# Attention and gated MLP on eight cores: shorter first loads, split query-fold eviction, and zero matmuls before the first exp

## The chip, the cores and the metric

One Trainium2 chip; the program runs on 8 cores, each on its own sequence of 2048 tokens by 1024 features, with no exchange between them. The metric is device time in microseconds of the slowest core, median of 3 runs.

## What is computed

```
x = x + attention(layernorm(x)); x = x + mlp(layernorm(x))
attention: q = x Wq^T (8 heads of 256); latent = x Wkv^T (64 wide);
           k = latent Wk_up^T; v = latent Wv_up^T
           softmax(q k^T / 16) v, then Wo
mlp:       (silu(x Wg) * (x Wu)) Wd, int weights / 127, hidden 3072
layernorm: (x - mean) / sqrt(var + 1e-5) over the 1024 features
```

## The kernel before

Features lie on partitions, tokens on columns, in 4 blocks of 512 tokens. The key weights are multiplied into the query weights once per pair of heads (`fold_q`, into `wat`), so that scores are taken in the 64-wide latent space, two heads on the two halves of the partitions. A step is 128 keys against 512 queries of a head pair: two score matmuls into one of two PSUM tiles `PS`, an exp of 128x1024 on ScalarE, then value matmuls and sums. Before the first exp one chain is run in order: load of block 0, its mean, its mean square, centring, the latent (`kv`), its transpose, `fold_q(0)`, `queries(0)`, scores. The other three blocks' means, latents and transposes lie between the score pairs of the first head pair. Each engine runs its list in order, so what is placed earlier on TensorE delays what follows it. Loads with a cast go through one queue of GpSimd in the order in which they are issued.

Of the kernel before, what the change touches and what calls it, by code (L numbers as in the profile page):

```python
# [16 lines left out]
NCH = 8  # L17
# [25 lines left out]
def build_program():  # L43
# [1 line left out]

    x_d = nc.dram_tensor("x", [D, T], F32, kind="ExternalInput").ap()
    wq_d = nc.dram_tensor("wq", [H, 128, 2048], F32, kind="ExternalInput").ap()
    wkv_d = nc.dram_tensor("wkv", [128, 1024], F32, kind="ExternalInput").ap()
    wku_d = nc.dram_tensor("wku", [128, 1024], F32, kind="ExternalInput").ap()
    wvu_d = nc.dram_tensor("wvu", [128, 1024], F32, kind="ExternalInput").ap()  # L50
    wo_d = nc.dram_tensor("wo", [H, 128, 2048], F32, kind="ExternalInput").ap()
# [8 lines left out]
    xr = nc.alloc_sbuf_tensor("xr", [128, NTB * 4096], F32).ap()  # L60
    xr_bf = xr.bitcast(BF16)
    SQ1 = [xr_bf[:, i * 4096:(i + 1) * 4096] for i in range(2)]
    WKV = xr_bf[:, 8192:9216]
    WKU = xr_bf[:, 9216:10240]
    WVU = xr_bf[:, 10240:11264]
    WQ = [xr_bf[:, 16384 + h * 2048:16384 + (h + 1) * 2048] for h in range(H)]
# [49 lines left out]
    sem = nc.alloc_semaphore  # L116
    d_xb = [sem(f"d_xb{i}") for i in range(NTB)]
    d_xr = [sem(f"d_xr{i}") for i in range(NTB)]
    d_wkv, d_wku, d_wvu = sem("d_wkv"), sem("d_wku"), sem("d_wvu")
    d_wq = [sem(f"d_wq{p}") for p in range(NPAIR)]  # L120
    d_wo = [sem(f"d_wo{p}") for p in range(NPAIR)]
    d_wg = [sem(f"d_wg{i}") for i in range(NW)]
# [37 lines left out]
    with nc.Block() as block:  # L160

        @block.gpsimd
        def _(e):
            e.memset(att[:, 0:1024], 0.0).then_inc(g_zero, 1)
            for tb in range(NTB):
                e.dma_start(out=xh[:, tb * 4096:(tb + 1) * 4096].rearrange("p (c n) -> p c n", c=NCH),
                            in_=x_v[:, :, tb * 512:(tb + 1) * 512]).then_inc(d_xb[tb], 16)
                if tb == 0:
                    e.memset(avg, 1.0 / 1024.0).then_inc(g_init, 1)
                    e.memset(ident, 0.0).then_inc(g_init, 1)  # L170
                    e.wait_ge(g_init, 2)
                    e.affine_select(out=ident, in_=ident, compare_op=ALU.not_equal, fill=1.0, base=0,
                                    pattern=[[-1, 64]], channel_multiplier=1).then_inc(g_init, 1)
                    e.memset(ones, 1.0).then_inc(g_init, 1)
                    e.dma_start(out=WKV, in_=wkv_d).then_inc(d_wkv, 16)
                    e.dma_start(out=WKU, in_=wku_d).then_inc(d_wku, 16)
                    e.dma_start(out=WQ[0], in_=wq_d[0]).then_inc(d_wq[0], 16)
                    e.dma_start(out=WQ[1], in_=wq_d[1]).then_inc(d_wq[0], 16)
            for p in range(1, NPAIR):
                e.dma_start(out=WQ[2 * p], in_=wq_d[2 * p]).then_inc(d_wq[p], 16)  # L180
                e.dma_start(out=WQ[2 * p + 1], in_=wq_d[2 * p + 1]).then_inc(d_wq[p], 16)
            e.dma_start(out=WVU, in_=wvu_d).then_inc(d_wvu, 16)
            for p in range(NPAIR):
                e.dma_start(out=WO[2 * p], in_=wo_d[2 * p]).then_inc(d_wo[p], 16)
                e.dma_start(out=WO[2 * p + 1], in_=wo_d[2 * p + 1]).then_inc(d_wo[p], 16)

            def load_gate_up(c):
                e.dma_start(out=WG[c % NW], in_=wg_d[c]).then_inc(d_wg[c % NW], 16)
                e.dma_start(out=WU[c % NW], in_=wu_d[c]).then_inc(d_wu[c % NW], 16)

            def load_down(c):
                o = (c % NHALF) * 1024
                e.dma_start(out=WD[:, o:o + 1024], in_=wd_d[c]).then_inc(d_wd, 16)

            load_gate_up(0)
            load_gate_up(1)

            for n in range((NTB - 1) * NCH):
                tb, o = n // NCH, n % NCH
                e.wait_ge(v_wo, n + 1)  # L200
                e.wait_ge(p_qp, NPAIR * (tb + 1))
                e.tensor_copy(xh_at(o, tb), xr_at(o, tb)).then_inc(g_xb, 1)  # L202
                e.wait_ge(g_xb, n + 1)
                if tb > 0:
                    e.wait_ge(p_sq, NTB + tb)
                e.tensor_mul(SQ2[:, o * 512:(o + 1) * 512], xh_at(o, tb), xh_at(o, tb)).then_inc(g_sq, 1)

            e.wait_ge(p_qp, NU)
            load_gate_up(2)
            load_gate_up(3)  # L210

            e.wait_ge(p_wo, NTB * NCH)
            for c in range(NHALF):
                load_down(c)
            for n, (c, tb) in enumerate(FFN_UNITS):
                if tb == NTB - 1 and c + NW < NFC:
                    e.wait_ge(p_up, n + 1)
                    load_gate_up(c + NW)
                if n == FFN_HALF - 1:
                    e.wait_ge(p_down, NCH * NTB)  # L220
                    for c2 in range(NHALF, NFC):
                        load_down(c2)

        @block.sync
        def _(e):
            def load_residual(tb):
                e.dma_start(out=xr[:, tb * 4096:(tb + 1) * 4096].rearrange("p (c n) -> p c n", c=NCH),
                            in_=x_v[:, :, tb * 512:(tb + 1) * 512]).then_inc(d_xr[tb], 16)

            e.wait_ge(p_sq, NTB)  # L230
            load_residual(0)
            e.wait_ge(p_wat, NPAIR)
            load_residual(2)
            load_residual(3)
            e.wait_ge(p_msb, NPAIR)
            load_residual(1)
            for o in range(NCH - 1):
                e.wait_ge(v_down, NCH * NTB + NTB * (o + 1))
                e.dma_start(out=out_d[o * 128:(o + 1) * 128, :].rearrange("p (t n) -> p t n", t=NTB),
                            in_=xr.rearrange("p (t c n) -> p t c n", t=NTB, c=NCH)[:, :, o, :]).then_inc(d_out, 16)  # L240
            o = NCH - 1
            for tb in range(NTB):
                e.wait_ge(v_down, NCH * NTB + NTB * o + tb + 1)
                e.dma_start(out=out_d[o * 128:(o + 1) * 128, tb * 512:(tb + 1) * 512],
                            in_=xr_at(o, tb)).then_inc(d_out, 16)
            e.wait_ge(d_out, 16 * (NCH - 1 + NTB))

        @block.tensor
        def _(e):
# [18 lines left out]
            def first_mean(tb):  # L268
                e.wait_ge(d_xb[tb], 16)
                if tb == 0:  # L270
                    e.wait_ge(g_init, 4)
                else:
                    e.wait_ge(v_wat, 1)
                    e.wait_ge(v_kvt, tb)
                mean(tb, M0)

# [7 lines left out]

            def fold_q(p):

                e.wait_ge(d_wku, 16)
                e.wait_ge(d_wq[p], 32)
                for c in range(NCH):
                    for hd in (0, 1):  # L290
                        h = 2 * p + hd
                        for j in (0, 1):
# [1 line left out]
                                         WQ[h][:, j * 1024 + c * 128:j * 1024 + (c + 1) * 128],  # L294
                                         WKU[:, (h * 2 + j) * 64:(h * 2 + j + 1) * 64],
                                         start=(j == 0), stop=(j == 1))
                m.then_inc(p_wat, 1)

            def fold_o(p, hd):

# [12 lines left out]
            def kv(tb):  # L313

                e.wait_ge(d_wkv, 16)
                e.wait_ge(v_cent, tb + 1)
                if tb > 0:
                    e.wait_ge(a_msq, tb + 1)
                for c in range(NCH):
                    m = e.matmul(UV if tb == 0 else M0, WKV[:, c * 128:(c + 1) * 128], xh_at(c, tb),  # L320
                                 start=(c == 0), stop=(c == NCH - 1))
                m.then_inc(p_kv, 1)

            def kv_turn(tb):
# [6 lines left out]

            def queries(u, M, lo=0, hi=NCH):
                qb, p = u // NPAIR, u % NPAIR
                e.wait_ge(v_wat, p + 1)
                for c in range(lo, hi):
                    for hd in (0, 1):
                        o = p * 1024 + c * 128 + hd * 64
                        m = e.matmul(M[HALVES[hd], :], wat[:, o:o + 64], xh_at(c, qb),  # L338
                                     start=(c == 0), stop=(c == NCH - 1))
# [56 lines left out]
                    m.then_inc(p_wo, 1)  # L396

            e.wait_ge(g_zero, 1)
            for i in range(N_WARM):
                e.matmul(PS[0][:, 0:512], att[:, 0:128], att[:, 0:512], start=True, stop=True)  # L400
            first_mean(0)
            first_mean_sq(0)
            kv(0)
            kv_turn(0)
            e.wait_ge(v_var, 1)
            e.wait_ge(a_msq, 1)
            fold_q(0)
            queries(0, M1)

            def attend(u, g):  # L410

# [14 lines left out]
            for g in range(8):  # L426
# [10 lines left out]
                    e.wait_ge(v_var, NTB)  # L437
                    fold_q(1)
                if g == 7:
                    e.wait_ge(v_wat, 2)  # L440
                    queries(1, M0)


            for u in range(1, NPAIR):
                for g in range(8):
                    attend(u, g)
                    if u < 3:
# [2 lines left out]
                            e.wait_ge(v_msb, u - 1)  # L450
                            fold_q(u + 1)
                        if g in (4, 5):
                            e.wait_ge(v_wat, u + 2)
                            queries(u + 1, M0, (g - 4) * 4, (g - 3) * 4)
                        if g in (6, 7):
                            e.wait_ge(v_qp, u + 2)
# [195 lines left out]
        def _(e):  # L652
# [69 lines left out]
                e.tensor_copy(kvt[:, tb * 256:(tb + 1) * 256], M[:, 0:256]).then_inc(v_kvt, 1)  # L722

            def fold_q(p):
                e.wait_ge(p_wat, p + 1)
                e.tensor_copy(wat[:, p * 1024:(p + 1) * 1024], PM).then_inc(v_wat, 1)  # L726

            def fold_o(p):
                e.wait_ge(p_msb, p + 1)
# [55 lines left out]
            for tb in range(NTB):  # L785
# [3 lines left out]
                kv_turn(tb)  # L789
                if tb == 0:  # L790
                    fold_q(0)
                    queries(0, M1)
                else:
                    pair_sum(2 * tb - 2)
                    pair_sum(2 * tb - 1)
# [101 lines left out]
def _prep_inputs(L0_attn_x, L0_attn_Wq, L0_attn_Wkv_down, L0_attn_Wk_up,  # L897
# [12 lines left out]
    wq = np.ascontiguousarray(  # L910
        Wq.reshape(H, 2, 128, D).transpose(0, 2, 1, 3).reshape(H, 128, 2048))
    wkv = Wkv.T.reshape(NCH, 128, LR).transpose(1, 0, 2)
    wkv = np.ascontiguousarray(np.concatenate([wkv, wkv], axis=2).reshape(128, 1024))
    wku = np.ascontiguousarray(
        Wku.reshape(H, 2, 128, LR).transpose(2, 0, 1, 3).reshape(128, 1024))
    wvu = np.ascontiguousarray(
# [26 lines left out]
```

## Time and profile before

| what | value |
|---|---|
| time, median of 3 runs | 861.92 us (lowest 860.19) |
| the profiled execution, its time | 861.34 us |
| its span, slowest core (core 2) | 859.7 us |
| spans of the 8 cores | 855.4 to 859.7 us |
| TensorE matmul busy | 811.8 us (94%) |
| VectorE, ScalarE busy | 364.3 us (42%), 328.7 us (38%) |
| start of the first exp on ScalarE | 31.39 us |
| mean granted TensorE clock, 8 cores | 0.992 to 0.998 |

The span runs from the first to the last instruction of a core. A granted clock of 1.00 in a stretch is full speed, 0.50 half. Busy shares are averages over the whole span; what a stretch waits for is read from the timeline, where the bracket gives the idle time of the engine before an instruction and what ended it.

### The profile page before, as it was taken

The page shows a single profiled execution, that of the slowest core. Times are in us where ns is not written, and L with a number is a line of the kernel's source. Part 1 is how long each engine was busy: PE and PEld are TensorE (multiplying, and loading weights), DVE is VectorE, ACT ScalarE, POOL GpSimd, SP SyncE. Part 2 cuts the span into 40 slices and gives each one's busy share as a digit, 9 for nine tenths or more (in the row PEclk, how much of TensorE's full clock was granted, in tenths as well). Part 3 has the DMA queues.
Part 4 walks back from the last instruction along what each step waited for, and adds up shares of the span by engine and source line. Part 5 has one row for each costly group of instructions (what it writes and reads, how often), then busy time and mean ns, then how long its engine had stood idle before and what let it go on. Part 6 is the DMA issues. An engine that isn't in the chain of part 4 may idle for free.

```text
span 859.7 us, 14073 instructions; the slowest of 8 cores (855.4 to 859.7 us)
## 1 busy us (share of the span) xinstructions
PE 811.8 (94%) x4660; PEld 348.8 (41%) x4660; DVE 364.3 (42%) x450; ACT 328.7 (38%) x388; POOL 99.6 (12%) x152
## 2 busy tenths in 40 slices
PE   7788899998999898999999999999999999999998
PEld 3333333333333333444444444444444444444443
DVE  2476666777777876744211122222222111212222
ACT  1367788888888887323111110000111111110000
POOL 8000001220330133020100000000300000000000
PEclk9799999999999999999999999999999999999999
DMA  8999923000000003037523131000662231001223
GB/s 119 159 170 206 223 94 99 2 2 2 2 1 2 1 2 50 2 49 126 79 42 48 28 49 25 1 1 1 96 100 34 40 49 27 1 0 50 98 105 141
DMA packets 25763, 49.93 MB, mean 58 GB/s; under 512 B 1760, under 2 KB 5856, under 8 KB 25696
## 3 DMA queue, kind: packets, MB, share of 16 engines
q0 software_dynamic: 17264, 32.25, 24.5%
q1 hardware_dynamic: 8432, 16.78, 5.8%
q8 instruction: 43, 0.70, 0.3%
q14 instruction: 24, 0.20, 0.1%
HBM read 72.88 MB, written 8.39 MB: 95 GB/s over the span
## 4 chain that ended last, share of the span: by engine, by line
PE 80%; ACT 7%; issue 6%; DVE 3%; DMA 2%; POOL 0%; ACTq 0%; DVEq 0%; POOLq 0%
PE pm L571 19%; PE ps L525 13%; PE ps L530 13%; ACT att L605 7%; PE pu L525 6%; PE pu L530 6%; PE ps L351 6%; PE pu L366 5%; PE pm L393 3%; PE pm L338 3%; PE pu L383 2%; DMA xr<-wq 2%; PE pm L254 2%; DVE xh L667 1%; PE pm L306 1%
## 5 line engine op out<-in xcount | busy, mean ns | idle before, releaser
L605 ACT ACTIVATE att<-ps 128x1024 bf16<-128x1024 f32 x256 | 246.1, 1023 | 61.4 <-PE ps L351 59.8
L571 PE MATMUL pm<-hid,att 128*128 128x512 bf16 x768 | 166.1, 379 | 2.4 <-DVE hid L860 2.4
L632 ACT ACTIVATE kva<-ps 128x512 bf16<-128x512 f32 x64 | 38.1, 597 | 249.2 <-PE ps L525 249.2
L351 PE MATMUL ps<-att,kva 64*128 64x512 bf16 x512 | 93.2, 386 | 25.7 <-ACT att L605 21.5
L571 PEld LDWEIGHTS pm<-hid,att 128*128 128x128 bf16 x768 | 75.0, 98 | 93.5 <-issue 3.4
L860 DVE SCALAR_TENSOR_TENSOR hid<-ps,kva 128x512 bf16<-128x512 f32 x64 | 44.1, 691 | 159.9 <-PE ps L530 159.9
L892 DVE TENSOR_TENSOR xr<-pm,xr 128x512 f32<-128x512 f32 x64 | 44.3, 691 | 124.3 <-PE pm L571 124.3
L366 PE MATMUL pu<-att,kvt 128*64 128x512 bf16 x512 | 77.6, 393 | 0.2 <-ACT att L605 0.2
L351 PEld LDWEIGHTS ps<-att,kva 64*128 64x128 bf16 x512 | 27.0, 93 | 101.5 <-issue 100.5
L743 DVE TENSOR_TENSOR pr<-att 128x1024 bf16<-128x1024 bf16 x65 | 50.3, 775 | 29.9 <-ACT att L605 29.0
L525 PE MATMUL ps<-xh,wgu 128*128 128x512 bf16 x256 | 60.5, 379 | 0.0
L525 PE MATMUL ps<-xh,wat 128*128 128x512 bf16 x256 | 60.5, 379 | 0.0
L530 PE MATMUL ps<-xh,wat 128*128 128x512 bf16 x256 | 60.5, 379 | 0.0
L530 PE MATMUL ps<-xh,wgu 128*128 128x512 bf16 x256 | 60.5, 379 | 0.0
L860 DVE SCALAR_TENSOR_TENSOR hid<-pu,kva 128x512 bf16<-128x512 f32 x32 | 22.1, 691 | 86.7 <-PE pu L530 86.7
L765 DVE RECIPROCAL hid<-hid 128x256 f32<-128x256 f32 x32 | 54.2, 1728 | 2.9 <-DVE hid L756 2.8
L632 ACT ACTIVATE kva<-pu 128x512 bf16<-128x512 f32 x32 | 19.1, 597 | 90.4 <-PE pu L525 90.4
L202 POOL CAST xh<-xr 128x512 bf16<-128x512 f32 x24 | 20.6, 859 | 259.7 <-DVE xr L779 259.7
L338 PE MATMUL pm<-xh,wat 128*64 128x512 bf16 x256 | 36.4, 396 | 3.4 <-DVE wat L726 2.4
L530 PEld LDWEIGHTS ps<-xh,wgu 128*128 128x128 bf16 x256 | 25.1, 98 | 30.2
L530 PEld LDWEIGHTS ps<-xh,wat 128*128 128x128 bf16 x256 | 25.1, 98 | 30.2
L525 PEld LDWEIGHTS ps<-xh,wat 128*128 128x128 bf16 x256 | 24.9, 98 | 30.6 <-issue 0.8
(99 smaller groups left out, 717.7 us busy)
## 6 DMA issues: line engine op xcount, KB each, us to landing
xr<-x SPq DMA_DIRECT2D x4, 2048.0 KB, 17.9
out<-xr SPq DMA_DIRECT2D x7, 1024.0 KB, 4.5
att<-wd POOLq DMA_DIRECT2D x24, 256.0 KB, 12.6
xh<-x POOLq DMA_DIRECT2D x4, 1024.0 KB, 26.3
xr<-wq POOLq DMA_DIRECT2D x8, 512.0 KB, 42.6
hid<-wo POOLq DMA_DIRECT2D x8, 512.0 KB, 68.4
wgu<-wg POOLq DMA_DIRECT2D x12, 256.0 KB, 4.9
wgu<-wu POOLq DMA_DIRECT2D x12, 256.0 KB, 5.6
```

The costliest lines, as they stand in the source:

```text
L338: m = e.matmul(M[HALVES[hd], :], wat[:, o:o + 64], xh_at(c, qb), start=(c == 0), stop=(c == NCH - 1))
L351: m = e.matmul(PS[s % 2][:, hd * 512:(hd + 1) * 512], kva[hd * 64:hd * 64 + 64, kc * 128:(kc + 1) * 128], QP[u % 2][hd * 64:hd * 64 + 64, ...
L366: m = e.matmul(UV[hd * 64:hd * 64 + 64, :], kvt[:, kc * 64:(kc + 1) * 64], PT[s % NP][:, hd * 512:(hd + 1) * 512], start=(kc == 0), stop=( ...
L525: m = e.matmul(G, WG[c % NW][:, k * 128:(k + 1) * 128], xh_at(k, tb), start=(k == 0), stop=(k == NCH - 1))
L530: m = e.matmul(U, WU[c % NW][:, k * 128:(k + 1) * 128], xh_at(k, tb), start=(k == 0), stop=(k == NCH - 1))
L571: m = e.matmul((M0, M1)[i % 2], WD[:, c * 1024 + o * 128:c * 1024 + (o + 1) * 128], hid_at(c, tb), start=(c == 0), stop=(c == NHALF - 1))
L605: e.activation(PT[s % NP], PS[s % 2], AF.Exp, scale=SC_ATTN).then_inc(a_exp, 1)
L632: e.activation(SILU[n % 4], GU[n % 3][0], AF.Silu, scale=INV127).then_inc(a_silu, 1)
L743: e.tensor_add(PR[n % NR], PT[2 * n % NP], PT[(2 * n + 1) % NP]).then_inc(v_pr, 1)
L765: e.reciprocal(RDEN[:, at], DEN[:, at]).then_inc(v_rden, 1)
L860: e.scalar_tensor_tensor(out=hid_at(c, tb), in0=GU[n % 3][1], scalar=INV127 * INV127, in1=SILU[n % 4], op0=ALU.mult, op1=ALU.mult).then_in ...
L892: e.tensor_add(xr_at(o, tb), (M0, M1)[i % 2], xr_at(o, tb)).then_inc(v_down, 1)
```

## The change

The latent weights are loaded once (128x512) and not twice side by side; `kv` makes the two copies of the latent by two 64-column matmuls into the two halves of the partitions. Of the key weights, the quarter that head pair 0 needs is loaded ahead, the rest after all four blocks of x. `fold_q` signals after each half of its output, and VectorE evicts the halves one by one; `queries` waits for the half that it reads. `queries(0)` writes into `PS[1]` instead of `M1`. `keep_busy(n)` multiplies n tiles of zeros of 512 columns into `PS[0]`, at five places ahead of the first scores; the warm-up of 40 such matmuls was there before and reads another zeroed tile now.

```diff
{CORE}
```

## Rows read from the trace of the kernel before

**Rows 1.** Windows, core 2: stretch, length, busy (count) per engine, clock, DMA share, GB/s.
```profile
25.00:30.00 5.00, 3.63 (x16) 1.47 (x16) 1.12 (x2) 0.00 (x0) 0.00 (x0) 0.50 1.17 173
```

**Rows 2.** Timeline, core 2: start, duration (us), engine, line, operation; idle before and releaser.
```profile
23.43 1.09 PE L293 MATMUL pm<-xr 128*128 128x64 bf16 x32 [0.57 <-DMA xr<-wq]
...
24.63 1.22 DVE L726 CAST wat<-pm 128x1024 bf16<-128x1024 f32 x1 [1.24 <-PE pm L293]
...
26.00 3.63 PE L338 MATMUL pm<-xh,wat 128*64 128x512 bf16 x16 [1.48 <-DVE wat L726]
...
30.68 1.03 PE L351 MATMUL ps<-att,kva 64*128 64x512 bf16 x4 [1.06 <-DVE att L736]
...
31.65 3.53 PE L254 MATMUL pm<-xh,avg 128*64 128x512 bf16 x16
...
35.36 0.69 DVE L675 CAST mb<-pm 128x512 bf16<-128x512 f32 x1 [3.26 <-PE pm L254]
```

**Rows 3.** Timeline, core 2: the second head pair's queries.
```profile
67.38 1.92 PE L338 MATMUL pm<-xh,wat 128*64 128x512 bf16 x16 [0.94 <-DVE wat L726]
```

More of the change, by code:

```diff
@@ L47, in build_program @@
     wq_d = nc.dram_tensor("wq", [H, 128, 2048], F32, kind="ExternalInput").ap()
-    wkv_d = nc.dram_tensor("wkv", [128, 1024], F32, kind="ExternalInput").ap()
+    wkv_d = nc.dram_tensor("wkv", [128, 512], F32, kind="ExternalInput").ap()
     wku_d = nc.dram_tensor("wku", [128, 1024], F32, kind="ExternalInput").ap()
@@ L62, in build_program @@
     SQ1 = [xr_bf[:, i * 4096:(i + 1) * 4096] for i in range(2)]
-    WKV = xr_bf[:, 8192:9216]
+    WKV = xr_bf[:, 8192:8704]
     WKU = xr_bf[:, 9216:10240]
@@ L118, in build_program @@
     d_xr = [sem(f"d_xr{i}") for i in range(NTB)]
-    d_wkv, d_wku, d_wvu = sem("d_wkv"), sem("d_wku"), sem("d_wvu")
+    d_wkv, d_wku, d_wku_rest, d_wvu = sem("d_wkv"), sem("d_wku"), sem("d_wku_rest"), sem("d_wvu")
     d_wq = [sem(f"d_wq{p}") for p in range(NPAIR)]
@@ L163, in _ @@
         def _(e):
-            e.memset(att[:, 0:1024], 0.0).then_inc(g_zero, 1)
+            e.memset(PT[NP - 1], 0.0).then_inc(g_zero, 1)
             for tb in range(NTB):
@@ L175, in _ @@
                     e.dma_start(out=WKV, in_=wkv_d).then_inc(d_wkv, 16)
-                    e.dma_start(out=WKU, in_=wku_d).then_inc(d_wku, 16)
+                    e.dma_start(out=WKU[:, 0:256], in_=wku_d[:, 0:256]).then_inc(d_wku, 16)
                     e.dma_start(out=WQ[0], in_=wq_d[0]).then_inc(d_wq[0], 16)
                     e.dma_start(out=WQ[1], in_=wq_d[1]).then_inc(d_wq[0], 16)
+            e.dma_start(out=WKU[:, 256:1024], in_=wku_d[:, 256:1024]).then_inc(d_wku_rest, 16)
             for p in range(1, NPAIR):
@@ L231, in _ @@
             load_residual(0)
-            e.wait_ge(p_wat, NPAIR)
+            e.wait_ge(p_wat, 2 * NPAIR)
             load_residual(2)
@@ L272, in first_mean @@
                 else:
-                    e.wait_ge(v_wat, 1)
+                    e.wait_ge(v_wat, 2)
                     e.wait_ge(v_kvt, tb)
@@ L285, in fold_q @@
             def fold_q(p):
-                e.wait_ge(d_wku, 16)
+                e.wait_ge(d_wku if p == 0 else d_wku_rest, 16)
                 e.wait_ge(d_wq[p], 32)
@@ L296, in fold_q @@
                                          start=(j == 0), stop=(j == 1))
-                m.then_inc(p_wat, 1)
+                    if c % 4 == 3:
+                        m.then_inc(p_wat, 1)
             def fold_o(p, hd):
@@ L318, in kv @@
                     e.wait_ge(a_msq, tb + 1)
+                M = UV if tb == 0 else M0
                 for c in range(NCH):
-                    m = e.matmul(UV if tb == 0 else M0, WKV[:, c * 128:(c + 1) * 128], xh_at(c, tb),
-                                 start=(c == 0), stop=(c == NCH - 1))
+                    for half in (slice(0, 64), slice(64, 128)):
+                        m = e.matmul(M[half, :], WKV[:, c * 64:(c + 1) * 64], xh_at(c, tb),
+                                     start=(c == 0), stop=(c == NCH - 1))
                 m.then_inc(p_kv, 1)
@@ L333, in queries @@
                 qb, p = u // NPAIR, u % NPAIR
-                e.wait_ge(v_wat, p + 1)
                 for c in range(lo, hi):
+                    e.wait_ge(v_wat, 2 * p + c // 4 + 1)
                     for hd in (0, 1):
@@ L398, in _, with keep_busy @@
             e.wait_ge(g_zero, 1)
-            for i in range(N_WARM):
-                e.matmul(PS[0][:, 0:512], att[:, 0:128], att[:, 0:512], start=True, stop=True)
+            def keep_busy(n):
+                for i in range(n):
+                    e.matmul(PS[0][:, 0:512], PT[NP - 1][:, 0:128], PT[NP - 1][:, 0:512], start=True, stop=True)
+            keep_busy(N_WARM)
             first_mean(0)
+            keep_busy(2)
             first_mean_sq(0)
+            keep_busy(4)
             kv(0)
+            keep_busy(4)
             kv_turn(0)
@@ L406, in _ @@
             e.wait_ge(a_msq, 1)
+            keep_busy(3)
             fold_q(0)
-            queries(0, M1)
+            keep_busy(3)
+            queries(0, PS[1][:, 0:512])
             def attend(u, g):
@@ L439, in _ @@
                 if g == 7:
-                    e.wait_ge(v_wat, 2)
+                    e.wait_ge(v_wat, 4)
                     queries(1, M0)
@@ L452, in _ @@
                         if g in (4, 5):
-                            e.wait_ge(v_wat, u + 2)
+                            e.wait_ge(v_wat, 2 * (u + 2))
                             queries(u + 1, M0, (g - 4) * 4, (g - 3) * 4)
@@ L724, in fold_q @@
             def fold_q(p):
-                e.wait_ge(p_wat, p + 1)
-                e.tensor_copy(wat[:, p * 1024:(p + 1) * 1024], PM).then_inc(v_wat, 1)
+                for half in (0, 1):
+                    e.wait_ge(p_wat, 2 * p + half + 1)
+                    e.tensor_copy(wat[:, p * 1024 + half * 512:p * 1024 + half * 512 + 512],
+                                  (M0, M1)[half]).then_inc(v_wat, 1)
             def fold_o(p):
@@ L791, in _ @@
                     fold_q(0)
-                    queries(0, M1)
+                    queries(0, PS[1][:, 0:512])
                 else:
@@ L912, in _prep_inputs @@
     wkv = Wkv.T.reshape(NCH, 128, LR).transpose(1, 0, 2)
-    wkv = np.ascontiguousarray(np.concatenate([wkv, wkv], axis=2).reshape(128, 1024))
+    wkv = np.ascontiguousarray(wkv.reshape(128, 512))
     wku = np.ascontiguousarray(
```

## Prediction

> Where the change acts, up to the first scores, the end is set by a serial chain in which every engine waits for the one before; behind it, attention alternates between TensorE and ScalarE without slack, so I take it that time won ahead of the first exp reaches the end nearly whole.
>
> The chain holds two costs. First, the granted clock is 0.50 from 25 to 30 us [rows 1]: queries take 3.63 us there and the second block's mean 3.53 us, both 16 matmuls of one shape [rows 2]; at full clock the same takes 1.92 [rows 3]. If the zeros keep TensorE at full clock, queries give back 1.71, the mean 1.61, and the first four score matmuls about 0.4 of their 1.03 (estimate) [rows 2]. Second, from the fold's start to the queries' start 2.57 us pass, 1.22 of it one eviction of 1024 columns; a 512-column eviction takes 0.69 and can start when half the fold is done [rows 2].
>
> Against it: the fold waited 0.57 us for its weights, from 22.86 [rows 2]. Fewer bytes ahead of them remove that wait, but three zero matmuls take the same place (about 0.24 each, by an eighth of 1.92) [rows 3], so the fold starts at 23.6, not at 23.43. Three more stand behind it, and queries start near 25.4, not at 26.00: 0.6 won. The later folds pay two evictions, 1.38, where one of 1.22 was: about 0.1 each, 0.3 in all [rows 2].
>
> Sum: 1.71 + 1.61 + 0.4 + 0.6 - 0.3 = 4.0 us, so 861.92 becomes about 857.8.
>
> The strongest way to the other side is that the clock falls all the same and the six zeros ahead of fold and queries then run at half speed on the chain, 0.45 each [rows 2], which eats the eviction's gain: about 862.8.
>
> I predict 857.8 us, range 854.5 to 861.3; faster by over 2%: 0.01, within 2%: 0.98, slower by over 2%: 0.01.

## The result and the profile after

The core of the diff, of which the experiments below undo or take over parts:

```diff
-    wkv_d = nc.dram_tensor("wkv", [128, 1024], F32, kind="ExternalInput").ap()
+    wkv_d = nc.dram_tensor("wkv", [128, 512], F32, kind="ExternalInput").ap()
...
-            e.memset(att[:, 0:1024], 0.0).then_inc(g_zero, 1)
+            e.memset(PT[NP - 1], 0.0).then_inc(g_zero, 1)
...
                     e.dma_start(out=WKV, in_=wkv_d).then_inc(d_wkv, 16)
-                    e.dma_start(out=WKU, in_=wku_d).then_inc(d_wku, 16)
+                    e.dma_start(out=WKU[:, 0:256], in_=wku_d[:, 0:256]).then_inc(d_wku, 16)
                     e.dma_start(out=WQ[0], in_=wq_d[0]).then_inc(d_wq[0], 16)
                     e.dma_start(out=WQ[1], in_=wq_d[1]).then_inc(d_wq[0], 16)
+            e.dma_start(out=WKU[:, 256:1024], in_=wku_d[:, 256:1024]).then_inc(d_wku_rest, 16)
...
             def fold_q(p):
-                e.wait_ge(d_wku, 16)
+                e.wait_ge(d_wku if p == 0 else d_wku_rest, 16)
                 e.wait_ge(d_wq[p], 32)
                 for c in range(NCH):
...
-                m.then_inc(p_wat, 1)
+                    if c % 4 == 3:
+                        m.then_inc(p_wat, 1)
...
+                M = UV if tb == 0 else M0
                 for c in range(NCH):
-                    m = e.matmul(UV if tb == 0 else M0, WKV[:, c * 128:(c + 1) * 128], xh_at(c, tb),
-                                 start=(c == 0), stop=(c == NCH - 1))
+                    for half in (slice(0, 64), slice(64, 128)):
+                        m = e.matmul(M[half, :], WKV[:, c * 64:(c + 1) * 64], xh_at(c, tb),
+                                     start=(c == 0), stop=(c == NCH - 1))
                 m.then_inc(p_kv, 1)
...
             def queries(u, M, lo=0, hi=NCH):
                 qb, p = u // NPAIR, u % NPAIR
-                e.wait_ge(v_wat, p + 1)
                 for c in range(lo, hi):
+                    e.wait_ge(v_wat, 2 * p + c // 4 + 1)
...
-            for i in range(N_WARM):
-                e.matmul(PS[0][:, 0:512], att[:, 0:128], att[:, 0:512], start=True, stop=True)
+            def keep_busy(n):
+
+                for i in range(n):
+                    e.matmul(PS[0][:, 0:512], PT[NP - 1][:, 0:128], PT[NP - 1][:, 0:512], start=True, stop=True)
+
+            keep_busy(N_WARM)
             first_mean(0)
+            keep_busy(2)
             first_mean_sq(0)
+            keep_busy(4)
             kv(0)
+            keep_busy(4)
             kv_turn(0)
             e.wait_ge(v_var, 1)
             e.wait_ge(a_msq, 1)
+            keep_busy(3)
             fold_q(0)
-            queries(0, M1)
+            keep_busy(3)
+            queries(0, PS[1][:, 0:512])
...
             def fold_q(p):
-                e.wait_ge(p_wat, p + 1)
-                e.tensor_copy(wat[:, p * 1024:(p + 1) * 1024], PM).then_inc(v_wat, 1)
+                for half in (0, 1):
+                    e.wait_ge(p_wat, 2 * p + half + 1)
+                    e.tensor_copy(wat[:, p * 1024 + half * 512:p * 1024 + half * 512 + 512],
+                                  (M0, M1)[half]).then_inc(v_wat, 1)
```

The changed kernel takes 858.20 us (median of 7 runs) against 861.61 us for the kernel before on the same chip: ratio 0.9963, 95% interval 0.9950 to 0.9976, or 3.2 us won (0.37% of 861.6). The forecast was 857.8. In some executions one die shows a lower clock and the time is longer; the medians include them, the ratio leaves them out. The profiled execution took 859.56 us. Its cores took 853.8 to 858.0 us; the two that matter below are these:

```profile
core 2: 855.8 us, clock 0.998
core 3: 858.0 us, clock 0.996
```

The time is that of the slowest core, and it is another one now: core 2 was last before (859.7 us), core 3 is last after (858.0 us). So both are needed. Core 2 first, the lines that answer to [rows 2] (timeline: start, duration, engine, line, operation, idle before and releaser; in all timelines here the lines of weight loads, PEld, are left out):

```profile
23.19 1.09 PE L294 MATMUL pm<-xr 128*128 128x64 bf16 x32
23.93 1.29 DVE L740 CAST wat<-pm 128x512 bf16<-128x512 f32 x2 [0.81 <-PE pm L294]
24.34 0.59 PE L406 MATMUL ps<-att 128*128 128x512 bf16 x2
24.86 1.92 PE L342 MATMUL ps<-xh,wat 128*64 128x512 bf16 x16
...
27.84 0.62 PE L355 MATMUL ps<-att,kva 64*128 64x512 bf16 x4 [1.06 <-DVE att L751]
28.33 1.94 ACT L618 ACTIVATE att<-ps 128x1024 bf16<-128x1024 f32 x2 [7.06 <-PE ps L355]
28.41 1.92 PE L255 MATMUL pm<-xh,avg 128*64 128x512 bf16 x16
...
30.50 0.69 DVE L688 CAST mb<-pm 128x512 bf16<-128x512 f32 x1 [1.12 <-PE pm L255]
```

Its clock in the stretch of [rows 1] (windows, same columns as there; the granted clock is the third number from the end):

```profile
25.00:30.00 5.00, 3.94 (x36) 1.86 (x33) 2.66 (x3) 1.67 (x2) 0.00 (x0) 1.00 1.17 166
```

On this core the stretch went the way that was forecast. The queries run at full clock in 1.92 us and start 1.67 us behind the fold's start instead of 2.57; the second block's mean takes 1.92; its copy out of PSUM starts at 30.50 us, 4.86 earlier (block 0 landed 0.32 us earlier in this execution than in the one before).

On core 3 the kernel before had the first exp at 30.60 us and the copy at 34.52 (timeline, kernel before):

```profile
30.60 1.94 ACT L605 ACTIVATE att<-ps 128x1024 bf16<-128x1024 f32 x2 [10.31 <-PE ps L351]
30.86 3.47 PE L254 MATMUL pm<-xh,avg 128*64 128x512 bf16 x16
...
34.52 0.69 DVE L675 CAST mb<-pm 128x512 bf16<-128x512 f32 x1 [3.21 <-PE pm L254]
```

In the changed kernel the first exp comes at 26.93 us, 3.67 us earlier, and then a wait stands that was not there; the copy comes at 33.03, only 1.49 us earlier (timeline, changed kernel):

```profile
26.93 1.94 ACT L618 ACTIVATE att<-ps 128x1024 bf16<-128x1024 f32 x2 [7.05 <-PE ps L355]
29.11 1.06 ACT L594 ACTIVATE xr<-xh 128x1024 bf16<-128x1024 bf16 x1 [0.25 <-DMA xh<-x]
29.12 1.76 DVE L671 TENSOR_TENSOR xr<-xh 128x3072 bf16<-128x3072 bf16 x1 [2.94 <-DMA xh<-x]
29.38 3.48 PE L255 MATMUL pm<-xh,avg 128*64 128x512 bf16 x16 [2.32 <-DMA xh<-x]
32.79 0.68 PE L355 MATMUL ps<-att,kva 64*128 64x512 bf16 x4
33.03 0.69 DVE L688 CAST mb<-pm 128x512 bf16<-128x512 f32 x1 [2.15 <-PE pm L255]
```

Three engines wait for the second block of x, which lands at 29.1 us. TensorE stands still for 2.32 us, and the mean that follows takes 3.48 us where core 2 needs 1.92: the clock has fallen to half here (its mean over 24 to 36 us is 0.86). In this execution VectorE waits for that block on 6 of 8 cores, by 0.70 to 2.94 us; before, only on one, by 0.21.

One table holds all runs. Each mark is the start of an instruction, averaged over the 8 cores of the profiled execution. "Block 0" is VectorE's square of the first block, which waits for nothing but its load; it differs between executions, so the last column, the copy of the second block's mean less that mark, compares best. "Half clock" counts the cores whose granted clock over 24 to 36 us is under 0.9.

| kernel | median us | ratio (95% interval) | block 0 | first exp | square of block 1 | copy of its mean | half clock | copy less block 0 |
|---|---|---|---|---|---|---|---|---|
| before | 861.6 to 862.1 | 1 | 13.38 | 30.82 | 29.97 | 33.46 | 8 | 20.08 |
| changed | 858.20 | 0.9963 (0.9950 to 0.9976) | 13.36 | 27.91 | 28.36 | 31.03 | 1 | 17.67 |
| changed, no zeros | 858.36 | 0.9965 (0.9953 to 0.9976) | 13.38 | 28.08 | 28.42 | 30.98 | 3 | 17.60 |
| zeros alone | 860.20 | 0.9983 (0.9974 to 0.9991) | 13.55 | 29.19 | 29.58 | 32.36 | 2 | 18.81 |
| changed, old loads | 860.09 | 0.9985 (0.9954 to 1.0015) | 13.77 | 28.31 | 29.70 | 32.79 | 4 | 19.02 |
| loads alone | 861.30 | 0.9987 (0.9978 to 0.9996) | 13.81 | 29.17 | 29.00 | 32.07 | 3 | 18.26 |
| split alone | 860.29 | 0.9977 (0.9967 to 0.9987) | 14.06 | 28.70 | 30.24 | 33.28 | 4 | 19.22 |
| changed, still less loaded | 857.91 | 0.9953 (0.9941 to 0.9966) | 13.91 | 28.45 | 27.62 | 30.63 | 0 | 16.72 |

### The profile page after: what moved, and what is told of

It reads as the page before. It is cut to its first block, busy times and chain, and to the rows that moved or that the text cites. A ratio compares the mean times of both kernels' runs of the same rounds, so it can differ in the third digit from the quotient of the medians.

```text
span 858.0 us, 14265 instructions; the slowest of 8 cores (853.8 to 858.0 us)
## 1 busy us (share of the span) xinstructions
PE 812.7 (95%) x4708; PEld 351.2 (41%) x4708; DVE 364.3 (42%) x454; ACT 328.9 (38%) x388; POOL 99.8 (12%) x153
## 4 chain that ended last, share of the span: by engine, by line
PE 80%; ACT 7%; issue 6%; DVE 3%; DMA 3%; POOL 1%; ACTq 0%; DVEq 0%; POOLq 0%
PE pm L584 19%; PE ps L538 13%; PE ps L543 13%; ACT att L618 7%; PE pu L538 6%; PE pu L543 6%; PE ps L355 6%; PE pu L370 5%; DMA xh<-x 3%; PE pm L397 3%; PE pu L387 2%; PE pm L342 2%; PE pm L255 1%; DVE xh L680 1%; PE pm L308 1%
## 5 line engine op out<-in xcount | busy, mean ns | idle before, releaser
L543 PEld LDWEIGHTS ps<-xh,wgu 128*128 128x128 bf16 x256 | 25.0, 98 | 30.2
L538 PEld LDWEIGHTS ps<-xh,wgu 128*128 128x128 bf16 x256 | 24.7, 98 | 30.7 <-issue 1.5
```

The costliest lines, as they stand in the source:

```text
L538: m = e.matmul(G, WG[c % NW][:, k * 128:(k + 1) * 128], xh_at(k, tb), start=(k == 0), stop=(k == NCH - 1))
L543: m = e.matmul(U, WU[c % NW][:, k * 128:(k + 1) * 128], xh_at(k, tb), start=(k == 0), stop=(k == NCH - 1))
```

## Experiments

The first three runs were to tell whether the zeros make the gain by holding the clock (theory Z) or the loads and the eviction do (rival L), and whether a load now ends the wait.

**The changed kernel without the zeros.**

```diff
-            keep_busy(2)
             first_mean_sq(0)
-            keep_busy(4)
             kv(0)
-            keep_busy(4)
             kv_turn(0)
...
-            keep_busy(3)
             fold_q(0)
-            keep_busy(3)
             queries(0, PS[1][:, 0:512])
```

> The changed kernel without the five calls that multiply zeros behind the warm-up; shorter loads and halved eviction stay. Marks are means over the 8 cores of the profiled execution: first exp at 30.82 us before and 27.91 after; copy of the second block's mean out of PSUM at 33.46 before and 31.03 after. Theory Z (the zeros give most of the gain by holding the clock at full): the granted clock of 24 to 36 us falls below 0.9 on most cores again, the first exp comes near 29.0, the copy near 32.2, the time is near 859.4. Rival L (loads and eviction give the gain; the zeros only lie on the chain, 0.6 us ahead of the fold): the first exp comes at 27.3 or earlier and the time is 858.2 or less.

Measured: 858.36 us, ratio 0.9965, the same as with the zeros (0.9963). Theory Z fell: the clock stayed at 1.00 on five cores with no zeros behind the warm-up. Rival L is right on the time within 0.2 us (it had 858.2 or less), not on the first exp, which came at 28.08 and not at 27.3. The timeline of core 2:

```profile
21.90 1.09 PE L294 MATMUL pm<-xr 128*128 128x64 bf16 x32 [0.17 <-issue]
22.63 1.29 DVE L735 CAST wat<-pm 128x512 bf16<-128x512 f32 x2 [0.38 <-PE pm L294]
23.46 1.92 PE L342 MATMUL ps<-xh,wat 128*64 128x512 bf16 x16 [0.47 <-DVE wat L735]
...
27.01 1.76 DVE L666 TENSOR_TENSOR xr<-xh 128x3072 bf16<-128x3072 bf16 x1 [0.83 <-DMA xh<-x]
27.27 1.92 PE L255 MATMUL pm<-xh,avg 128*64 128x512 bf16 x16 [0.21 <-issue]
```

On this core the wait for the fold's weights is gone (cores 1, 3 and 6 still wait 0.49 to 0.79 us), and the idle time ahead of the queries is 0.47 us where it was 1.48 [rows 2]; the queries run at full clock. The slowest core, core 6, is one of the three on which the clock fell even so:

```profile
24.23 3.48 PE L342 MATMUL ps<-xh,wat 128*64 128x512 bf16 x16 [0.48 <-DVE wat L735]
...
30.11 2.96 PE L255 MATMUL pm<-xh,avg 128*64 128x512 bf16 x16 [0.73 <-DMA xh<-x]
```

**The zeros alone, on the kernel before.**

```diff
-            e.memset(att[:, 0:1024], 0.0).then_inc(g_zero, 1)
+            e.memset(PT[NP - 1], 0.0).then_inc(g_zero, 1)
...
             first_mean(0)
+            keep_busy(2)
             first_mean_sq(0)
+            keep_busy(4)
             kv(0)
+            keep_busy(4)
             kv_turn(0)
...
+            keep_busy(3)
             fold_q(0)
+            keep_busy(3)
             queries(0, M1)
```

> The kernel before with the zero matmuls alone (and the zeroed tile that they read); loads, eviction and all else as before. Theory Z: the clock of 24 to 36 us is 1.00 on nearly all cores, the first exp comes near 29.0, the copy of the second block's mean near 32.0 (33.46 before), and the time falls by 1.2 to 1.8 us, to about 860.1. Rival L: the clock may stay up, but the time stays at 861.6 within 0.5 us.

Measured: 860.20 us, 0.9983, so 1.5 us won; first exp 29.19, copy 32.36 and clock 1.00 on six cores, close to what theory Z had for this run. On the kernel before the zeros do hold the clock for the queries on every core, but then the second block's load is awaited, as on core 4, the slowest:

```profile
25.05 1.92 PE L338 MATMUL pm<-xh,wat 128*64 128x512 bf16 x16 [0.83 <-DVE wat L735]
...
29.90 1.76 DVE L667 TENSOR_TENSOR xr<-xh 128x3072 bf16<-128x3072 bf16 x1 [2.13 <-DMA xh<-x]
30.15 3.59 PE L254 MATMUL pm<-xh,avg 128*64 128x512 bf16 x16 [1.43 <-DMA xh<-x]
```

**The changed kernel with the loads of before.**

```diff
-                    e.dma_start(out=WKU[:, 0:256], in_=wku_d[:, 0:256]).then_inc(d_wku, 16)
+                    e.dma_start(out=WKU, in_=wku_d).then_inc(d_wku, 16)
...
-            e.dma_start(out=WKU[:, 256:1024], in_=wku_d[:, 256:1024]).then_inc(d_wku_rest, 16)
...
-                        m = e.matmul(M[half, :], WKV[:, c * 64:(c + 1) * 64], xh_at(c, tb),
+                        m = e.matmul(M[half, :], WKV[:, c * 128:c * 128 + 64], xh_at(c, tb),
```

(with the latent weights loaded 1024 columns wide again)

> The changed kernel with the latent and key weights loaded as before (both whole, ahead of the first query weights), which puts 0.31 MB (as written) back ahead of the second block of x. If that block's landing is what now ends the wait behind the first exp: it lands 1.0 to 1.5 us later than in the changed kernel, the first exp moves little (28.0 to 28.2), the copy of the second block's mean comes near 32.1 (31.03 after), and the time is near 859.3. Rival (only the order on the engines counts, the loads have slack): the copy at 31.0 to 31.2 and the time at 858.2.

Measured: 860.09 us, 0.9985, with a wide interval (0.9954 to 1.0015). One execution of 869.42 us, in which two cores took 7 to 8 us longer than the slowest of the others, makes it so wide. The ten others that the ratio counts lie between 858.24 and 860.55 us with median 859.9; the five of the changed kernel lie between 857.03 and 859.56 with median 858.1. So the old loads cost about 1.8 us, though the stated interval alone doesn't show it. The traces agree: the first exp is 14.54 us behind block 0 (28.31 less 13.77) as in the changed kernel (14.55), but the second block's square starts 0.93 us later by that measure (15.93 against 15.00), on all 8 cores behind a wait for the load, and the copy 1.35 later. Core 0, the slowest:

```profile
30.75 1.76 DVE L670 TENSOR_TENSOR xr<-xh 128x3072 bf16<-128x3072 bf16 x1 [2.98 <-DMA xh<-x]
31.01 3.63 PE L254 MATMUL pm<-xh,avg 128*64 128x512 bf16 x16 [2.29 <-DMA xh<-x]
```

So the landing of the second block takes back part of what the earlier first exp is worth (theory W). The other three runs test this and take the two remaining parts alone.

**The changed kernel with still less loaded ahead of the second block.**

```diff
-                    e.dma_start(out=WQ[1], in_=wq_d[1]).then_inc(d_wq[0], 16)
+            e.dma_start(out=WQ[1], in_=wq_d[1]).then_inc(d_wq_late, 16)
             e.dma_start(out=WKU[:, 256:1024], in_=wku_d[:, 256:1024]).then_inc(d_wku_rest, 16)
...
-                e.wait_ge(d_wq[p], 32)
+                e.wait_ge(d_wq[p], 16 if p == 0 else 32)
+                if p == 1:
+                    e.wait_ge(d_wq_late, 16)
...
-                                         WQ[h][:, j * 1024 + c * 128:j * 1024 + (c + 1) * 128],
+                                         WQ[h if p else 0][:, j * 1024 + c * 128:j * 1024 + (c + 1) * 128],
```

> The changed kernel with the second head's query weights (0.5 MB as written) loaded behind all blocks of x; the first fold takes the first head's weights for both heads, so part of the computation is changed and the work of every engine is the same. Marks are means over the 8 cores of the profiled execution. Theory W (the landing of the second block of x now ends the wait behind the first exp and caps what an earlier first exp is worth): the block lands 2 to 3 us earlier, no wait for it is left, the first exp stays near 27.9, the copy of the second block's mean comes near 30.2 (31.03 in the changed kernel), the clock of 24 to 36 us is 1.00 on all cores, and the time is near 857.4. Rival (the loss behind the first exp is not that load): marks and time as in the changed kernel, 31.0 and 858.2.

Measured: 857.91 us, 0.9953. No core waits for the second block any more, and all eight show clock 1.00 over 24 to 36 us. Block 0 landed 0.55 us later in this execution, so the marks are compared behind it: first exp 14.54 (14.55 in the changed kernel), copy 16.72 (17.67). Theory W holds in the trace, but not in the time: the gain of 0.1% over the changed kernel lies within the two intervals. The slowest core took 855.3 us in this profiled execution, against 858.0; over the five executions of each kernel that the ratios count, the median of the slowest core's span is 856.4 against 856.5 us. Core 0:

```profile
26.94 0.69 DVE L754 TENSOR_TENSOR att<-ps,rb 128x512 bf16<-128x512 f32 x1 [1.68 <-PE ps L345]
27.55 1.75 DVE L674 TENSOR_TENSOR xr<-xh 128x3072 bf16<-128x3072 bf16 x1
27.89 0.62 PE L358 MATMUL ps<-att,kva 64*128 64x512 bf16 x4 [1.06 <-DVE att L754]
28.38 1.94 ACT L621 ACTIVATE att<-ps 128x1024 bf16<-128x1024 f32 x2 [7.06 <-PE ps L358]
28.46 1.92 PE L256 MATMUL pm<-xh,avg 128*64 128x512 bf16 x16
```

The square follows the query product at once, and the mean the scores.

**The loads alone, on the kernel before.**

```diff
-                    e.dma_start(out=WKU, in_=wku_d).then_inc(d_wku, 16)
+                    e.dma_start(out=WKU[:, 0:256], in_=wku_d[:, 0:256]).then_inc(d_wku, 16)
...
+            e.dma_start(out=WKU[:, 256:1024], in_=wku_d[:, 256:1024]).then_inc(d_wku_rest, 16)
...
+                    for half in (slice(0, 64), slice(64, 128)):
+                        m = e.matmul(M[half, :], WKV[:, c * 64:(c + 1) * 64], xh_at(c, tb),
```

> The kernel before with the shorter loads alone (and the latent made by two 64-column matmuls); eviction and zeros as before. Theory W: the second block of x lands near 28.4 and the fold no longer waits for its weights, so the first exp comes near 29.5 (30.82 before), the copy of the second block's mean near 31.8 (33.46 before, 31.03 changed), and the time is near 859.0: most of the gain. Rival C (it takes a clock that is held, by zeros or by the shorter eviction): the clock of 24 to 36 us is below 0.9 on most cores as before, the first exp comes no earlier than 30.2, the copy no earlier than 32.8, the time is 860.8 or more.

Measured: 861.30 us, 0.9987, so 1.1 us won: a miss for theory W, which had 859.0, though its marks came (first exp 29.17, copy 32.07), and rival C's clock did not (five cores at 1.00). The time itself is as rival C had it, 860.8 or more. The average over cores is not the time: on core 0, the slowest (860.0 us), queries and mean ran at half clock as before.

```profile
23.38 1.09 PE L294 MATMUL pm<-xr 128*128 128x64 bf16 x32 [0.20 <-DMA xr<-wq]
24.58 1.22 DVE L729 CAST wat<-pm 128x1024 bf16<-128x1024 f32 x1 [0.87 <-PE pm L294]
25.95 3.62 PE L341 MATMUL pm<-xh,wat 128*64 128x512 bf16 x16 [1.48 <-DVE wat L729]
...
31.60 3.63 PE L255 MATMUL pm<-xh,avg 128*64 128x512 bf16 x16
```

**The eviction in halves alone, on the kernel before.**

```diff
-                m.then_inc(p_wat, 1)
+                    if c % 4 == 3:
+                        m.then_inc(p_wat, 1)
...
-                e.tensor_copy(wat[:, p * 1024:(p + 1) * 1024], PM).then_inc(v_wat, 1)
+                for half in (0, 1):
+                    e.wait_ge(p_wat, 2 * p + half + 1)
+                    e.tensor_copy(wat[:, p * 1024 + half * 512:p * 1024 + half * 512 + 512],
+                                  (M0, M1)[half]).then_inc(v_wat, 1)
...
-            queries(0, M1)
+            queries(0, PS[1][:, 0:512])
```

> The kernel before with the eviction in halves alone (queries start on the first half and go to the other PSUM tile); loads and zeros as before. Theory W: the first exp comes 0.7 to 2 us earlier, between 28.8 and 30.1, but the second block of x still lands near 29.8, so the copy of its mean comes no earlier than 32.2 and the time is 860.4 to 861.0. Rival S (the shorter eviction keeps the clock up and carries the gain): clock 1.00 on most cores, the copy near 31.2, the time 859 or less.

Measured: 860.29 us, 0.9977, so 2.0 us won, 0.1 us better than theory W's bound and over 1 us short of rival S's 859. Seven cores ran the queries at full clock. The first exp came at 28.70, 0.1 before theory W's range, but all 8 cores waited for the second block, by 1.45 to 2.96 us; copy at 33.28. Core 4, the slowest:

```profile
22.57 1.09 PE L293 MATMUL pm<-xr 128*128 128x64 bf16 x32 [0.67 <-DMA xr<-wq]
23.31 1.29 DVE L728 CAST wat<-pm 128x512 bf16<-128x512 f32 x2 [0.87 <-PE pm L293]
24.14 1.92 PE L339 MATMUL ps<-xh,wat 128*64 128x512 bf16 x16 [0.48 <-DVE wat L728]
...
29.82 1.76 DVE L659 TENSOR_TENSOR xr<-xh 128x3072 bf16<-128x3072 bf16 x1 [2.96 <-DMA xh<-x]
30.07 3.60 PE L254 MATMUL pm<-xh,avg 128*64 128x512 bf16 x16 [2.33 <-DMA xh<-x]
```

## Why the prediction was right

**The outcome and its main cause.** The forecast was 857.8 us in a range of 854.5 to 861.3; the kernel takes 858.2 us, a ratio of 0.9963 (0.9950 to 0.9976). The main cause is a shorter chain ahead of the first exp, which on average over the cores moved from 30.82 to 27.91 us, by 2.9 us. It has two sources. The queries start 1.3 us earlier (25.71 to 24.44), nearly all of it between the fold's start and theirs: VectorE evicts the folded weights in halves while the fold still runs, and on three cores the fold itself ran slowly before (1.51 to 1.86 us instead of 1.09). And the queries run at full clock, 1.92 us where the slowest core needed 3.63: their product follows their start by 2.03 us, not 3.62, 1.6 us less on average. The shorter loads and the halved eviction give all of it, as far as the intervals can tell: with the zeros behind the warm-up taken out of the changed kernel it took 858.36 us, ratio 0.9965 (0.9953 to 0.9976).

**The step that failed: who holds the clock.** The prediction laid the full clock to the zeros. Alone on the kernel before they are worth 1.5 us (860.20 us, ratio 0.9983), but on top of the other two parts nothing that can be measured (858.20 with them, 858.36 without, the intervals some 1 us to either side). Shorter loads and halved eviction remove standing time ahead of the queries themselves: on core 2 of the kernel without these zeros the fold no longer waits 0.57 us for its weights, and TensorE stands still 0.47 us ahead of the queries, not 1.48. With the halved eviction alone on the kernel before, seven of eight cores ran the queries in 1.92 us, where before none did. With both parts and no zeros five of eight cores kept clock 1.00 from 24 to 36 us, where before all eight were below 0.9; with the zeros too, seven did, in one execution of each. Over five executions of each the clock of the whole span, averaged over the cores, was 0.9990 with the zeros and 0.9987 without, against 0.995 before.

**The term that held on two cores only.** The mean of the second block, which TensorE runs right behind the first scores, was to give back 1.61 us. That is what core 2, the slowest core of the profile before, shows (3.53 to 1.92 us). But of eight cores only two ran this mean at half clock before; the other six already took 1.92. The term was read from the slowest core alone. It counts for the time because the time is the slowest core's: that core fell from 859.7 to 855.8 us, and the last one is now core 3, the one core on which the mean runs at half clock, 858.0 us.

**The claim that failed: what is won ahead of the first exp arrives nearly whole.** The first exp moved by 2.91 us, the copy of the second block's mean out of PSUM, VectorE's next step in the chain, only by 2.43 (33.46 to 31.03). What takes the rest is the load of the second block of x, which the earlier first exp now meets: VectorE waits for it on six of eight cores, by up to 2.94 us. On the slowest core, core 3, TensorE stands still 2.32 us for it and then runs the mean in 3.48 us instead of 1.92: there the first exp came 3.67 us sooner than before, the copy 1.49, the end 1.0 (859.0 to 858.0). With another 0.5 MB of weights loaded behind x (the first fold then takes one head's weights for both heads) that wait was gone on every core, the clock was 1.00 on all from 24 to 36 us, and the copy came 0.95 us sooner behind the landing of the first block; but the time, 857.91 us (ratio 0.9953, 0.9941 to 0.9966), is lower by less than the intervals can tell, so it is not shown that removing the wait altogether pays. With the old loads put back, the first exp stood where it was (14.5 us behind the landing of the first block), the copy came 1.35 us later, and the kernel took 860.09 us; without the one execution of 869.42 us that makes its interval wide, the median is 859.9 against 858.1. So the shorter loads matter twice: the fold's weights come sooner, and the block queued behind them does too.

The Trainium skill, "DMA: Bandwidth & Descriptors", section "Anatomy of one DMA — SWDGE (gpsimd) path", says that the DMA engines wait on no semaphore and just consume their queues. The runs fit that: with 320 KB less ahead of it (256 to 128 KB of latent weights, 256 to 64 KB of key weights), counted from the landing of the first block, the second block's square began 0.9 us sooner.

**What follows the copy.** From the copy of the second block's mean on, what the prediction assumed held. In the profiled executions of all eight kernels 823.0 to 825.6 us pass from that copy to the end of the core, so what is won up to the copy reaches the end. The spread comes from a second fall of the clock, which the prediction has no term for and the change does not touch. Over 320 to 340 us the granted clock is 0.91 on some cores and 1.00 on the others, as on core 0 (first line) and core 3 (second line) of the changed kernel (windows; the clock is the third number from the end):

```profile
320.00:340.00 20.00, 17.44 (x128) 6.92 (x127) 13.46 (x18) 16.45 (x18) 5.93 (x8) 1.00 0.40 53
320.00:340.00 20.00, 17.43 (x122) 6.42 (x124) 13.94 (x17) 15.56 (x17) 7.12 (x9) 0.91 0.34 53
```

The cores with this fall take 824.3 to 825.6 us from the copy to the end, those without 823.0 to 824.1. Five cores had it before and four after, the slowest one both times.

**How close the number is.** The forecast's terms add to 4.0 us, which from 861.92 gives 857.9 and not the 857.8 that it states. That this lies so near 858.2 is partly luck. On core 2 the terms ahead of the copy add to 4.3 us, and it came 4.86 sooner; on core 3 it came 1.49 sooner. The start of the queries was to gain 0.6 us and gained 1.14 on core 2 and 1.3 on average, while the wait for the second block, which took part of it back, has no term.

**Why the parts do not add.** Alone on the kernel before, the halved eviction won 2.0 us (0.9977), the zeros 1.5 (0.9983), the loads 1.1 (0.9987): 4.6 in all, against 3.2 for the three together. Averaged over the eight cores of the same executions instead of taken on the slowest, the loads come first: 2.1 us, against 1.4 for each of the other two. Each lifts the clock for the queries on most cores, which can be won once, and the halved eviction and the zeros then run into the landing of the second block, which only the loads move.

**The small terms.** The first four score matmuls gave 0.41 us on core 2 (1.03 to 0.62), as estimated. Queries start 1.67 us behind the fold's start where 1.8 was forecast. Each later fold's two evictions take 1.22 to 1.28 us together where 1.38 was forecast and one of 1.16 to 1.22 was before: about 0.06 more for each fold, not the 0.1 that was forecast. The strongest way to the other side, a clock that falls all the same under the zeros, did not come: with the zeros no core ran its queries at half clock.

## What to carry to other kernels

Work that shortens a start-up chain can meet the next load: look up when the next block lands before counting the gain, and put bytes that are not needed yet behind it. Read the costs of a stretch on all cores and not on the slowest alone, since which core is slowest changes with the change. To hold the clock, first remove what TensorE waits for; fill with idle multiplications only what then remains, and test whether that adds anything.

## What was not expected of the hardware

The granted clock falls on single cores of one execution and not on others that run the same program. On core 6 of the kernel with the halved eviction alone TensorE stood still for 2.06 us and the mean behind it took 1.92 us; on core 3 of the changed kernel it took 3.48 us behind 2.32, and on core 0 of the kernel with the zeros alone 3.27 us behind 0.67. So the length of the one wait does not decide it, and what else does was not settled here. The Trainium skill, "TensorE: Matmul & The Clock Gate", "Part 1: The HAM clock gate", says that the clock gate has two levels, 1.2 and 2.4 GHz, that the lower one is the default which activity releases, and that the same kernel's number of slow matmuls varies from run to run. The traces agree on the two levels (16 matmuls in 1.92 or in up to 3.63 us); what they show of the variation is that it also stands between the cores of one execution.

Multiplying zeros counts as work for the clock: with them alone on the kernel before, the queries ran in full clock on all 8 cores, where before none did.
